# Where the first two feed-forward sequences are evicted behind attention's last tiles, and when the last layer-norm scalars are made

**Profile.** One profiled execution on the slowest core, in us unless ns is written; L12 is line 12 of the kernel. 1 busy time (PEld: TensorE's weight loads), 2 busy tenths in 40 slices (PEclk: granted clock), 3 DMA queues, 4 the chain that ended last, 5 costly groups with the idle time before them and its releaser, 6 DMA issues.

```text
span 1460.6 us, 44279 instructions
## 1 busy us (share of the span) xinstructions
PE 1356.5 (93%) x14991; PEld 1099.9 (75%) x15023; DVE 1086.8 (74%) x3143; ACT 1218.9 (83%) x3943; POOL 1042.6 (71%) x981
## 2 busy tenths in 40 slices
PE   7987899999999999978998999999999999978996
PEld 6975777777777777767886777777777777767785
DVE  6867788888888888835546888888888888844664
ACT  5767899999999999965565999999999999975685
POOL 5878878788887877752323787887887788762575
PEclk9998999999999999999999999999999999999998
DMA  5101111111111111101001111111111111100011
GB/s 159 42 12 37 34 40 36 40 32 43 34 35 37 38 40 32 41 5 35 1 0 29 50 36 34 41 40 32 43 32 36 32 43 39 34 13 0 25 33 58
DMA packets 48078, 52.01 MB, mean 36 GB/s; under 512 B 6188, under 2 KB 32784, under 8 KB 48016
## 3 DMA queue, kind: packets, MB, share of 16 engines
q1 hardware_dynamic: 45280, 48.65, 12.9%
q10 hardware_dynamic: 2736, 2.58, 0.6%
HBM read 9.26 MB, written 4.19 MB: 9 GB/s over the span
## 4 chain that ended last, share of the span: by engine, by line
PE 60%; ACT 23%; issue 7%; DVE 6%; POOL 3%; ACTq 0%; DMA 0%; POOLq 0%; DVEq 0%
ACT prob L670 13%; PE ps L1469 9%; PE ps L1607 9%; PE ps L1506 8%; PE ps L1481 7%; PE ps L1659 5%; PE ps L1532 5%; PE ps L1580 4%; PE ps L1545 4%; ACT kT L728 3%; ACT sq L688 3%; ACT va L734 2%; PE ps L1498 2%; PE ps L1561 2%; DVE sT L1190 1%
## 5 line engine op out<-in xcount | busy, mean ns | idle before, releaser
L670 ACT ACTIVATE prob<-ps,smax 128x128 f32<-128x128 f32 x1024 | 364.6, 389 | 2.2 <-DVE smax L1184 2.2
L1190 DVE TENSOR_TENSOR sT<-ps,tab 128x512 f32<-128x512 f32 x512 | 326.0, 678 | 46.4 <-ACT sq L688 42.7
L490 POOL TENSOR_TENSOR prob<-prob,rsum 128x512 f32<-128x512 f32 x256 | 266.1, 1040 | 109.1 <-DVE rsum L1176 109.0
L475 POOL TENSOR_TENSOR qk_sum<-sT 128x1024 f32<-128x1024 f32 x128 | 302.3, 2362 | 52.4 <-DVE sT L1190 51.1
L1469 PE MATMUL ps<-wqkv_hl,hT 128*128 128x512 f32 x1152 | 333.2, 416 | 1.9 <-DVE u L1298 1.1
L483 POOL TENSOR_TENSOR qk_sum<-qk_sum,rn 128x512 f32<-128x512 f32 x256 | 261.7, 1043 | 67.1 <-DVE rn L1244 62.1
L670 ACT ACTIVATION_READ_ACCUMULATOR prob<-ps,smax 128x1 f32 x1024 | 236.1, 231 | 0.0
L1469 PEld LDWEIGHTS ps<-wqkv_hl,hT 128*128 128x128 f32 x1152 | 200.0, 191 | 30.9 <-issue 1.9
L1184 DVE TENSOR_REDUCE smax<-ps 128x4 f32<-128x512 f32 x256 | 174.8, 683 | 52.3 <-PE ps L1506 50.4
L679 ACT ACTIVATE pT<-ps 128x512 f32<-128x512 f32 x256 | 159.5, 623 | 39.5 <-PE ps L1481 39.2
L1481 PE MATMUL ps<-id_f,prob 128*128 128x128 f32 x1024 | 164.3, 283 | 6.9 <-POOL prob L490 4.4
(11 more groups left out here) (194 smaller groups left out, 2479.0 us busy)
## 6 DMA issues: line engine op xcount, KB each, us to landing
vb<-va SPq DMA_DIRECT2D x224, 128.0 KB, 2.2
xpair<-xf SPq DMA_DIRECT2D x64, 128.0 KB, 2.0
x<-in_x_dram SPq DMA_DIRECT2D x16, 256.0 KB, 2.8
out_dram<-x SPq DMA_DIRECT2D x16, 256.0 KB, 2.3
wqkv_s<-in_wqkv_dram SPq DMA_DIRECT2D x1, 768.0 KB, 4.6
wqkv_s<-in_wqkv_dram ACTq DMA_DIRECT2D x1, 768.0 KB, 4.4
w_s<-in_w_dram ACTq DMA_DIRECT2D x2, 341.0 KB
rot_s<-in_rot_dram SPq DMA_DIRECT2D x1, 512.0 KB, 5.8
```

Source lines behind the costliest of these rows:

```text
L475: nc.gpsimd.tensor_tensor(qk_sum[:, :, :], qk_c[:, :, :], qk_s[:, :, :], ALU.add).then_inc(summed, 1)
L490: nc.gpsimd.tensor_tensor(part, part, rsum[:, a * PAIRS:(a + 1) * PAIRS].unsqueeze(2).to_broadcast([P, PAIRS, P]), ALU.mult).then_inc(pn_r ...
L670: last = nc.scalar.activation(prob[:, j, :], ps[:, 3 + a, i * P:(i + 1) * P], ACT.Exp, bias=smax[:, j:j + 1], accum_out=psum_p[:, j:j + 1])
L1190: return nc.vector.tensor_tensor(dst[:, w, :].rearrange("p a (h d) -> p a h d", d=DH)[:, :, :, to:to + n], ps[:, w, :].rearrange("p a (h d ...
```

**Old kernel.**

| what | value |
|---|---|
| median of three runs | 1466.52 us (1464.78 to 1466.71) |
| profiled execution, own time / span | 1462.52 us / 1460.6 us |
| busy in the span: PE / ACT / DVE / POOL | 93% / 83% / 74% / 71% |
| chain that ended last: PE / ACT / issue / DVE / POOL | 60% / 23% / 7% / 6% / 3% |

**Reference program.**

```python
x = x + layernorm(retention(layernorm(x)))      # x: (16, 512, 128)
h = layernorm(x)
for l in range(2):                              # 8 heads of 64, window 64
    t = shift_token(h)                          # the second half of the features comes from the row before
    q, k, v = split(t @ wqkv[l])                # q, k: l2norm, scale, rotation
    h = h + local_attention(q, k, v) @ wo[l]
    t = layernorm(shift_token(h)) * ln_g + ln_b
    a, g = split(t @ w1[l] + b1[l])             # 341 columns each
    h = h + (a * gelu(g)) @ w2[l] + b2[l]
x = x + layernorm(h)
```

**Change tried.** GpSimd normalises sequence 0 inside attention step 63 and sequence 1 after step 64 (before: both later). TensorE transposes sequence 0 in step 65 and sequence 1 in step 66, each behind the products of probabilities and values, and sequence 2 behind step 67; the first `w1` product lies inside step 66, and two of three `w2` chunks of sequence 0 are moved ahead of feed-forward step 3. VectorE, not ScalarE, evicts the sequences 0 and 1, and rounds sequence 0. ScalarE loads its gelu table after the last transposed probabilities are fetched. `last_join` comes before VectorE's low part, `last_roots` is spread over the steps 4 to 7, the move of its scalars is in step 8 (before: 6), and `scalars_of_rows` in step 63 comes before the row maxima. Not shown: the part of `last_roots` that is only indented, `statistics` (the two `bn_stats` under a name of their own) and `w2_product` (the loop over chunks under a name).

```diff
-            def step(t):
+            def step(t, between=None):
                 sums(t.back(1))
                 scale(t.back(1))
-                for a in range(2):
-                    normalise_p(t.back(2), a)
+                normalise_p(t.back(2), 0)
+                if between:
+                    between()
+                normalise_p(t.back(2), 1)
 ...
             for l in range(DEPTH):
-                tile_steps(pool, l, BEGUN[l], NT + 1, step)
+                tile_steps(pool, l, BEGUN[l], NT - 1, step)
 ...
-                ffn(0, 0)
+                step(Tile(l, SEQS - 1, TILES - 1), between=lambda: ffn(0, 0))
+                step(Tile(l, SEQS - 1, TILES))
+                ffn(1, 1)
                 pool.wait_ge(w1_hi, l + 1)
                 nc.gpsimd.tensor_tensor(w1_hl[:, 1, :].bitcast(F32R), w1_s[:, :], w1_hl[:, 0, :], ALU.subtract).then_inc(w1_lo, 1)
                 step(Tile(l, SEQS - 1, TILES + 1))
-                seq_steps(pool, 1, 6 if l + 1 == DEPTH else 3, ffn, lambda k: step(Tile(l + 1, 0, k)) if l + 1 < DEPTH else None)
 ...
-                    if on(n, 1):
+                    if n == 2:
+                        exponents(Tile(l, SEQS - 1, TILES + 3))
+                    if on(n, 1) and n != 2:
 ...
                     if on(n, 1):
+                        r = g - 1
                         act.wait_ge(hnT_in, r + 1)
 ...
                 exponents(Tile(l, SEQS - 1, TILES + 1))
                 evict(Tile(l, SEQS - 1, TILES + 2))
+                exponents(Tile(l, SEQS - 1, TILES + 2))
                 nc.scalar.preload_act_table_set("gelu_and_others")
-                act.wait_ge(norm_ready, 2 * l + 1)
-                ffn(1, 1)
-                exponents(Tile(l, SEQS - 1, TILES + 2))
-                exponents(Tile(l, SEQS - 1, TILES + 3))
                 seq_steps(act, 2, 5 if l + 1 == DEPTH else 2, whole, beside)
 ...
-            def last_roots(l):
+            def last_roots(l, k):
+
 ...
+                newton = Newton(dve, nc, f_newt, NEWTON_STEPS * l, var, half, y, tmp)
+                if k == 0:
+                    dve.wait_ge(mom_read, l + 1)
 ...
+                    return
+                if k == 1:
+                    dve.wait_ge(h_step, own + 5)
+                    newton.seed()
+                    newton.guess()
+                newton.square(k - 1)
+                newton.times_v(k - 1)
+                newton.update(k - 1)
+                if k == NEWTON:
+                    dve.wait_ge(f_newt, NEWTON_STEPS * (l + 1))
+                    nc.vector.tensor_copy(norm[:, 0, a:b, 0], y)
+                    nc.vector.scalar_tensor_tensor(out=norm[:, 1, a:b, 0], in0=total, scalar=-0.25, in1=y,
+                                                   op0=ALU.mult, op1=ALU.mult).then_inc(norm_own, 1)
 ...
+                if t.at(FOLD + 2):
+                    scalars_of_rows(t.layer)
 ...
-                if t.at(FOLD + 2):
-                    scalars_of_rows(t.layer)
 ...
-                tile_steps(dve, l, BEGUN[l], NT + 2, step)
+                tile_steps(dve, l, BEGUN[l], NT + 1, step)
 ...
-                    if on(n, 1):
-                        dve.wait_ge(hnT_hi, g)
-                        nc.vector.tensor_tensor(hnT_hl[:, 1, :].bitcast(F32R), hnT[:, 0:SEQ], hnT_hl[:, 0, :],
-                                                ALU.subtract).then_inc(hnT_lo, 1)
                     if n == 4:
                         last_join(l)
-                    if n == 6:
+                    if n == 8:
                         neighbours(l, 1)
+                    if on(n, 1) and n != 2:
+                        split_hn(g)
                     if on(n, 2):
                         r = g - 2
                         for c in range(CH):
+                            if n == 2 and c == 1:
+                                add_last(l)
+                            if n == 2 and c == 2:
+                                split_hn(g)
                             dve.wait_ge(gelu_done, CH * r + c + 1)
                             if past(n, 3):
                                 dve.wait_ge(w2_done, CH * (r - 1) + c + 1)
@@ -1313,19 +1333,51 @@
 
                     if n == 3:
                         last_moments(l)
-                    if n == 4:
-                        last_roots(l)
+                    if 4 <= (n or 0) < 8:
+                        last_roots(l, n - 4)
 ...
-                late = [Tile(l, SEQS - 1, TILES + k) for k in (2, 3, 4)]
+                def evict_hn(s):
+
+                    g = l * SEQS + s
+                    if s:
+                        dve.wait_ge(hnT_lo, g)
+                    for part, dst, src in ((slice(64, P), slice(0, 1), norm0[64:P, s:s + 1]),
+                                           (slice(0, 64), slice(0, SEQ), ps[0:64, 1, :]),
+                                           (slice(64, P), slice(1, SEQ + 1), ps[64:P, 1, :])):
+                        if dst.stop == SEQ:
+                            dve.wait_ge(hnT_done, g + 1)
+                        last = nc.vector.tensor_scalar(hnT[part, dst], src, lgb_s[part, 0:1], lgb_s[part, 1:2], ALU.mult, ALU.add)
+                    last.then_inc(hnT_in, 1)
+
+                def split_hn(g):
+
+                    dve.wait_ge(hnT_hi, g)
+                    nc.vector.tensor_tensor(hnT_hl[:, 1, :].bitcast(F32R), hnT[:, 0:SEQ], hnT_hl[:, 0, :],
+                                            ALU.subtract).then_inc(hnT_lo, 1)
+
+                def add_last(l):
+
+                    n = NT - 1
+                    dve.wait_ge(wo_done, NT * (l + 1))
+                    nc.vector.tensor_tensor(xf[:, n, :], xf[:, n, :], ps[:, 2, 2 * P:3 * P], ALU.add).then_inc(x_attn, 1)
+
+                late = [Tile(l, SEQS - 1, TILES + k) for k in (1, 2, 3, 4)]
+                step(late[0], rest=False)
                 dve.wait_ge(ffn_w_in, 16 * N_FFN_W * (l + 1))
-                step(late[0], rest=False)
-                ffn(1, 1)
+                dve.wait_ge(norm_ready, 2 * l + 1)
+                evict_hn(0)
+                dve.wait_ge(hnT_in, l * SEQS + 1)
+                nc.vector.tensor_copy(hnT_hl[:, 0, :].bitcast(F32R), hnT[:, 0:SEQ]).then_inc(hnT_hi, 1)
+                split_hn(l * SEQS + 1)
                 step(late[0], front=False)
-                step(late[1])
+                step(late[1], rest=False)
+                evict_hn(1)
+                step(late[1], front=False)
+                statistics(late[2].back(5))
                 ffn(2, 2)
-                step(late[2])
+                statistics(late[3].back(5))
                 seq_steps(dve, 3, 4, ffn, lambda k: step(Tile(l + 1, 0, k)) if l + 1 < DEPTH else None)
 ...
-            def step(t, front=True, rest=True, between=None):
 ...
+                if behind_values:
+                    behind_values()
 ...
-                tile_steps(pe, l, BEGUN[l], NT + 2, step)
 ...
-                    if n == 1:
-                        transpose_hn()
-                        step(Tile(l, SEQS - 1, TILES + 2))
-                        return
-                    if n == 2:
-
-                        pe.wait_ge(w1_lo, l + 1)
-                        pe.wait_ge(ffn_w_in, 16 * N_FFN_W * (l + 1))
-                        w1_product(0)
-                        step(Tile(l, SEQS - 1, TILES + 3), between=lambda: w1_product(1))
-                        transpose_hn()
-                        pe.wait_ge(x_attn, NT * (l + 1))
-                        w1_product(2)
-                        return
+                    def w2_product(chunks):
+
+                        r = g - 3
+                        for c in chunks:
+                            pe.wait_ge(u_ready, CH * r + c + 1)
+                            for i in range(TILES):
+                                last = mm(ps[:, 7, i * P:(i + 1) * P], u[0:HC, c, i * P:(i + 1) * P], w2_s[:, c, :],
+                                          start=(c == 0 and i == 0), stop=(c == CH - 1), skip_group_check=True)
+                            last.then_inc(w2_done, 1)
+
+                    return w1_product, transpose_hn, w2_product
+
+                def ffn(s, n):
+                    g = l * SEQS + s
+                    w1_product, transpose_hn, w2_product = parts(s, n)
                     if on(n, 2):
                         w1_product(0)
-                    if on(n, 1):
+                    if on(n, 1) and n != 3:
                         transpose_hn()
-                    if n in (4, 6):
+                    if n in (4, 8):
 ...
-                    if n == 6:
+                    if n == 8:
                         move_scalars(l, 1)
 ...
-                        elif n == 6:
+                        elif n == 8:
 ...
+                        w2_product((CH - 1,) if n == 3 else range(CH))
+
+
+                t65, t66, t67 = (Tile(l, SEQS - 1, TILES + k) for k in (1, 2, 3))
+                t_hn = [parts(s, s)[1] for s in (1, 2, 3)]
+                product = parts(2, 2)[0]
+
```

(41 more changed lines are left out.)

**Effect.** Change in run time: -1.5%.

The kernel after the change takes 1443.43 us, median of four runs (1441.35 to 1445.59), against 1465.65 us for the kernel before in the same comparison: a ratio of 0.9849, 95% interval 0.983 to 0.9868. The profiled execution after took 1445.59 us (span 1443.8 us), so the traces show 17 us of the 22.

What follows compares the result with a forecast made beforehand. TensorE's waits and lowered clock in the turn from attention to feed-forward were taken as the removable cost: 13 us per layer, less about 3, put at 10 to 12, twice: 20 to 24 us off, 1444 us, range 1435 to 1456.

Steps and rivals of the forecast that it cites:

- The waits for the last scalars: Turn to feed-forward: TensorE's waits of 1.7 us for moments and 1.7 us for last scalars go, plus 1.7 us of clock.
- The early start of the first sequences: Attention's drain: first sequence starts some 8 us earlier, removing TensorE's waits of 3.0 us (last attention output) and 2.8 us (u).
- the 2 us for the clock: First w1 chunk, 2.91 us, behind the drain's waits: full clock regained, some 2 us per layer at a ratio of 1.6.
- VectorE, idle there, takes the evictions: Attention's drain: VectorE has idle time for the evictions, taking ScalarE's eviction out of TensorE's 3.0 us wait.
- GpSimd's normalising fits its gap: Attention's end: GpSimd's earlier normalising costs about 2.1 us and fits its gap of 2.28 us.
- Attention's own chain hardly moves: Attention: its chain should hardly move, as GpSimd's normalising fits a gap and VectorE is idle; no size given.
- 13 us less 3: Per layer: waits 9.2 us plus clock 1.7 and 2 us; less 2 us for early w2 chunks, 1 us for new waits and clock.
- 10 to 12: Gain in us per layer said to remain after the giving back, taken twice: 20 to 24 us.
- The strongest way to the other side: Attention's last tiles delayed by normalising and evictions, 2 to 5 us per turn, about 1474 us; slower by over 0.2%: chance 0.05.

**Why the prediction was right, and which of its terms were wrong.**

The forecast was 1444 us, and 1443.4 us was measured. **The main cause of the gain is that TensorE's waits in the turn from attention to feed-forward were taken out, in three parts that nearly add up.** With the placing of the first sequences alone the kernel took 1458.4 us, 6.5 us less than before (1464.9); with the last scalars alone (those of the sequences 14 and 15; their moments joined ahead of the split, in which VectorE makes a sequence's low part, and their roots spread over the steps), 1455.7 us, 9.3 less (before: 1465.0); with only the row scalars (the layer-norm scalars of the sequences 0 to 13, made in attention step 63) ahead of the row maxima, 1459.7 us, 5.2 less. The three make 21.0 us; together they gave 22.2. The traces show the cause directly: over the two turns TensorE's idle time fell from 33.7 to 17.9 us, which is 15.9 of the 18.9 us by which the turns got shorter. The rest of the 22.2 us is about what the clock gave: its mean over the runs rose from 0.981 to 0.985, by an estimate 5 us of 1450.

- *The waits for the last scalars* were priced at two waits of 1.7 us and 1.7 us of lower clock per layer, 10.2 us. The size was right, 9.3 us alone, but it was made of other things. Putting these scalars back in the changed kernel cost 7.7 us and brought back the two waits and a third that the prediction did not see: 1.5 us for `u` in layer 1, because VectorE's split took 2.65 us in place of 0.69 beside GpSimd's split of the next layer's `wqkv`. Against that, TensorE now waits 1.4 us for the scalars in step 8, and a fall of the clock follows. The lower clock itself gave little back: 0.982 with this part alone, 0.981 before.
- *The early start of the first sequences* was priced at the waits of 3.0 and 2.8 us and 2 us of clock per layer, less 3 us given back: 9.6 us. Over-sized: 6.5 us. The first `w1` chunk started 6.0 us earlier in the span, and not the 8 us that were forecast. The two waits went, and what was given back came nearly as priced: the wait for the last normalised probabilities grew from 2.2 to 3.2 us, and one of 1.8 us for `u` came. It is the 2 us for the clock that failed: the mean was 0.980 with the placing alone and 0.981 before, and in its trace the clock of layer 1 was 1.00 behind the drain (637 to 649 us) but 0.84 behind the wait for the row scalars (617 to 628 us). Nor do the 2 us follow from what they were worked out from: a chunk of 2.91 us at the ratio of 1.6 loses 1.1 us.
- *VectorE, idle there, takes the evictions*: no part of the gain that shows. With the same evictions on ScalarE, at the same places, the kernel took 1444.05 us, and TensorE was idle 17.8 us in the two turns, against 17.9. The place in the order is what counts.
- *GpSimd's normalising fits its gap*: right; in layer 1 the probabilities followed it without idle time, 0.3 us after the reciprocals that they wait for.
- *Attention's own chain hardly moves*: a term was left out here. The prediction did not price the row scalars, which the diff moves ahead of the row maxima in step 63. Alone that is worth 5.2 us, and putting it back in the changed kernel cost 8.1 us. Alone, the wait for them falls from 1.8 to 0.6 us in each layer, and TensorE's idle time by just these 2.4 us; the other 2.8 us stay open, for the clock is 0.981 as before. In the changed kernel the cost is hardly idle time (0.5 us) but clock: 0.979 with the row scalars late, 0.985 with them early, by an estimate 8.7 us of 1450. A fall stood behind the wait of 1.8 us in four of eight turns, but in neither turn of the changed kernel with the row scalars put back. Why this order, together with the placing, goes with a higher clock stays open.

So the number was right partly by luck. About 3 us too much for the early start and 1 us too much for the last scalars stand against 5 us or more left out for the row scalars. And the prediction's own terms, 13 us less 3, make 10 us per layer and 20 in all; the "10 to 12" that it went on with, and the 22.5 us that it took off, had no term for the rest. The strongest way to the other side, that evictions and normalising delay the last tiles and the kernel ends at about 1474 us, did occur in small: VectorE's chain put 1.1 us of idle time before the last exponentials of ScalarE. It was some 1 us per layer, not 2 to 5.

**What to carry to other kernels.**

Price each moved line of a diff by the wait that it stands in front of, the small ones too: five reductions of 0.3 us that one step's TensorE waits for were worth nearly as much as the placing of two sequences (5.2 us and 6.5 us). Where an engine's work is moved into a gap of a drain, the order decides and the engine may not; try the same place on the engine that had it. List the waits over the whole stretch that a change can reach: one of 1.5 us, which was part of the gain, stood just behind the window that was read. Do not price a fallen clock at one place of one trace: with the wait in front of it gone, the clock fell elsewhere, and only the mean over several runs told what was won.

**What the hardware showed that was not expected.**

A tiny copy can cost a microsecond. The last scalars' copy in step 7 (8 elements in each partition), in the timelines of VectorE and GpSimd of the kernel after:
```profile
692.18 1.04 POOL L625 TENSOR_TENSOR xn<-xf,norm 128x512 f32<-128x512 f32 x1 [5.15 <-PE ps L1672]
692.22 1.03 DVE L1166 COPY norm<-e_tmp 128x8 f32<-128x8 f32 x1
...
693.16 0.15 DVE L1167 SCALAR_TENSOR_TENSOR norm<-e_tmp 128x8 f32<-128x8 f32 x1
```
Its neighbours on VectorE took 0.15 to 0.17 us; it ended with GpSimd's operation, which had started 0.04 us before it, and some 0.9 us of TensorE's wait of 1.36 us hang on it (an estimate: 1.03 us less the neighbours' time). In the drain both sides lengthened, in the timeline of the kernel after:
```profile
634.12 1.10 POOL L627 TENSOR_TENSOR xn<-xn,norm 128x512 f32<-128x512 f32 x1
...
634.36 1.42 DVE L1357 TENSOR_TENSOR hnT_hl<-hnT,hnT_hl 128x512 fp32r<-128x512 f32 x1
...
635.18 2.08 POOL L633 TENSOR_TENSOR w_hl<-w_s,w_hl 128x682 fp32r<-128x682 f32 x1
...
636.52 0.37 ACT L674 ACTIVATE prob<-ps,smax 128x128 f32<-128x128 f32 x1 [1.14 <-DVE smax L1205]
```
The split takes 0.69 us in the steady steps, and GpSimd's split of `w1` took 1.64 us before. Here VectorE's split ended 0.56 us after GpSimd's normalising, and GpSimd's split 1.48 us after VectorE's: each took about its usual time from the end of the other. So did the split of 2.65 us, which ended 0.54 us after GpSimd's split of `wqkv` (3.45 us), beside which it ran. The Trainium skill, page "SBUF — State Buffer", section "Who interferes with whom", says that VectorE's copies in its two-port modes and its operations with two SBUF inputs contend with GpSimd for ports that the two share, and that the one issued later is blocked; these rows agree.

The granted clock differs between executions of one program: the eight runs with the row scalars alone had mean clocks of 0.977 to 0.985 and took 1457.9 to 1465.8 us. The Trainium skill, page "TensorE: Matmul & The Clock Gate", section "What's actually happening", says that the number of slow matmuls at a kernel's start differs from run to run of the same kernel; here it is the mean clock of a whole run that differs, and no run here shows how many matmuls at the start were slow.
